# Two layers of attention and expert mixtures: dispatched tiles get their weights three ahead, the second group is counted earlier, fetches are signalled per sequence, ScalarE makes the chunk scale

## The chip, the cores and the metric

The kernel runs on one core of a Trainium2 chip. The metric is the device time of one execution in microseconds (us); less is better. It is float32 throughout.

## What is computed

Four sequences of 512 rows of 128 numbers go through four stages, each `x = layernorm(x + stage(x))`:

1. causal attention with 16 heads of 64;
2. a mixture of 8 experts (128 to 256 to 128, relu), of which each row takes its best 2;
3. a recurrent memory: the rows are seen as 4 sequences of 512 steps, and each has a memory M of 64 x 128;
4. a mixture of 8 experts (128 to 512 to 128, silu), again the best 2 of each row, with biases and a two-layer router.

The third stage is one long dependence:

```
def step(M, kv):
    k_t, v_t = kv
    v_pred = einsum('bf,bfd->bd', k_t, M)
    surprise = norm(v_t - v_pred)
    M = M + eta * surprise * outer(k_t, v_t)
    return _ln2(M)        # normalised over all 64 x 128 numbers
```

The fourth one is, for each row n, `y = x + sum_e w[n, e] * (silu(x @ we1[e] + be1[e]) @ we2[e] + be2[e])`, with w zero outside the two chosen experts.

## The kernel before

Five instruction streams are written out by hand, one for each engine, and they meet only at semaphores; the order in each stream is the order of the code.

**Stages in time.** Attention and the first mixture take the first 640 us. Then the memory scan runs (632 to 1354 us), then the last stage.

**The scan.** The recurrence is done in 32 chunks of 16 steps, for the four sequences at once on four partitions. A step works on tiny tiles. VectorE's `add_linear(t)` makes `level` from `partial` and w, `turn_slopes(t)` corrects the slopes (L1412), `carry_eps(t)` and `clamp(t + 1)` make y and the squared step, `add_square` makes the next `partial`. ScalarE makes w (a root, L1837) from y, and tau of the next step (a root, L1845). Into steps 3, 4 and 5 of each chunk VectorE also puts the chunk's scale rho: a reciprocal at step `RHO_STEP` = 3 (L1471), then `rho[0]` (L1473) and the 4x4 diagonal `rho_diag` (L1474), then the square `rho[1]` (L1477, recorded on the line of the helper `tt`, L1209). The diagonal goes to TensorE (L782 and L834), the square is used at the chunk's end (L1490). ScalarE does the chunk's copies out of PSUM and the scaling of the memory between its roots. TensorE makes the tables of the next chunk beside this.

**The last stage.** Sequence 0 goes through all 8 experts densely (`hidden_tiles(u)` and `expert_out(u)` on TensorE, `keep_hidden(u)` on ScalarE, `add_expert(u)` on VectorE); experts 0 to 3 (`DENSE_FIRST` = 4) stand before the dispatched tiles and 4 to 7 behind them. Sequences 1 to 3 are dispatched: `rank(g)` counts with matmuls how many rows chose each expert, `place_tokens(g)` on VectorE gives each row its two slots and each tile of 128 slots its expert, `scatter(g)` on GpSimd writes the rows to their slots in device memory (one indirect DMA for each 128 rows and choice), `load_slots(g)` on SP brings them back in expert order. Group 0 is sequence 1 (15 tiles), group 1 is sequences 2 and 3 (23 tiles), 38 tiles in all.

A tile n takes these steps, in a loop on each engine:

- VectorE `copy_weights(n)`: a register load of the tile's expert number, then a copy of that expert's first weights (128x512) into a ring of three places `w1_ring` (kept in `tR`). It waits until the hidden part of tile n - 3 is done.
- TensorE `slot_hidden(n)`: four matmuls (the profile records eight) against the ring's place; before every fourth tile the rows of four tiles are transposed (`slots_to_columns`).
- ScalarE `keep_slot_hidden(n)`: four silu instructions.
- TensorE `slot_out(n)`: a register load and four matmuls with the second weights, into one of two banks. TensorE's order is `slot_hidden(n + 2)`, then `slot_out(n)`.
- VectorE `keep_slots(n)`: copies the result to `y_ring`; SP stores four at a time.

In VectorE's loop the turn n is `copy_weights(n + 2)`, then extra work of some turns (among it `place_tokens(1)` at turn 2), then `keep_slots(n)`. On TensorE extra work hangs on a turn by the table `AFTER_OUT`: `rank(1)` behind `slot_out(1)`, and bias and gate matmuls at others. SP's queue in this stage is: loads of group 0, stores of the first two quads of tiles, loads of group 1, further stores. GpSimd's queue is: scatters of groups 0 and 1, then `bring_back` (gathers of the results, 8 a sequence: sequence 1, later 2 and 3) and the small powers for the layernorms. `add_choice(b, k)` on VectorE adds the fetched results of sequence b; it waits on `came_back` of its group.

Lines: L782 and L834 use `rho_diag`; L959 and L970 are the dense matmuls, L983 the transposes of rows, L999 the hidden part and L1014 the out part of a tile, L911 to L916 `rank`; L1611 and L1618 are the weight copy and the result copy; L1209 and L1212 are the helpers `tt` and `stt`.

Of the kernel before, what the change touches and what calls it, by code (L numbers as in the profile page):

```python
# [5 lines left out]
def seq_postln_kernel(nc, ins, out, scratch):  # L6
# [12 lines left out]
    ALU = mybir.AluOpType  # L19
# [6 lines left out]
    ST = S // P  # L26
# [40 lines left out]
    with ExitStack() as ctx:  # L67
# [57 lines left out]
        with ExitStack() as A:  # L125
# [59 lines left out]
            rho_diag = sb("rho_diag", [B, B], scope=A)  # L185
            rho_rep = sb("rho_rep", [F, B], scope=A)
# [62 lines left out]
        mem_loaded, k_low, k_exped, kv_kept, q_done, q_kept, T_staged, gram_done, gram_kept = map(  # L249
            sem, "mem_loaded k_low k_exped kv_kept q_done q_kept T_staged gram_done gram_kept".split())  # L250
        rms_T, k_done, v_done, v_kept, k_made, kT_done, kT_kept, vT_done, vT_kept, q_low, q_exped = map(
            sem, "rms_T k_done v_done v_kept k_made kT_done kT_kept vT_done vT_kept q_low q_exped".split())
# [6 lines left out]
        partial_made, slope_ready, rescaled, rho_made, rho_out, rho_kept, mem_scaled, wT_done, wT_kept = map(  # L259
            sem, "partial_made slope_ready rescaled rho_made rho_out rho_kept mem_scaled wT_done wT_kept".split())  # L260
# [8 lines left out]
        memT_done, memT_kept, mw_done, mw_kept, mo_done, mo_kept = map(  # L269
            sem, "memT_done memT_kept mw_done mw_kept mo_done mo_kept".split())  # L270
# [10 lines left out]
        came_back = [sem(f"came_back{g}") for g in range(len(GROUPS))]  # L281
# [22 lines left out]
        AFTER_OUT = {1: ("rank", 1), 2: ("gateT", 0), 4: ("bias", 1), 6: ("be", 0), 8: ("gateT", 1), 9: ("be", 1), 10: ("gateT", 2),  # L304
# [164 lines left out]
        def _(pool):  # L469
# [58 lines left out]
            def bring_back(g, b):  # L528
                for st in range(ST):
                    i = b * ST + st  # L530
                    for k in range(2):
                        pool.indirect_dma_start(back[b][k][:, st, :], None, scratch[f"y{g}"],  # L532
                                                bass.IndirectOffsetOnAxis(ap=slot_u[:, k, i - ST:i - ST + 1], axis=0)).then_inc(came_back[g], 16)
# [24 lines left out]
        def _(pe):  # L558
# [203 lines left out]
            for c in range(NCH):  # L762
# [20 lines left out]
                if c == NCH - 1:  # L783
# [7 lines left out]
                    m.then_inc(memT_done, 1)  # L791
                    pe.wait_ge(memT_kept, 1)
# [250 lines left out]
            expert_out(3)  # L1043
            slots_to_columns(0)
            slot_hidden(0)
            slot_hidden(1)
            for n in range(NS):
# [3 lines left out]
                if what == "rank":  # L1051
                    rank(which)
# [13 lines left out]
        def _(dve):  # L1066
# [78 lines left out]
            def memory_inputs(b, at):  # L1145
# [30 lines left out]
                if at == 4:  # L1176
                    dve.wait_ge(k_done, b + 1)
                    dve.tensor_scalar(flat(k_exp[:, :, :]), banks[5][:, 0:ST * F], 0.0, None, ALU.min).then_inc(k_low, 1)
                    dve.wait_ge(q_done, b + 1)
                    dve.tensor_scalar(q_exp[:, :], banks[4][0:F, :], 0.0, None, ALU.min).then_inc(q_low, 1)  # L1180
                if at == 5:
                    dve.wait_ge(k_exped, b + 1)
                    dve.wait_ge(kT_done, b)
                    stt(flat(k_rows[:, :, :]), banks[5][:, 0:ST * F], 0.0, flat(k_exp[:, :, :]), ALU.max, ALU.add).then_inc(k_made, 1)
                    dve.wait_ge(q_exped, b + 1)
# [179 lines left out]
            dve.sem_inc(tabs_made, 1)  # L1365
# [10 lines left out]
            for c in range(NCH):  # L1376
# [85 lines left out]
                for t in range(CH):  # L1462
# [25 lines left out]
                dve.wait_ge(T_made, n0 + CH)  # L1488
                last = level[:, VAR:NR:TAU_SQ[1] - VAR]
# [545 lines left out]
```

## Time and profile before

| | us |
|---|---|
| median of 3 runs | 1596.53 (1595.54 to 1596.73) |
| the profiled execution | 1595.52 |
| its span on the core | 1593.5 |
| TensorE busy | 1132.1 (71%) |
| VectorE busy | 1070.0 (67%) |
| ScalarE busy | 836.2 (52%) |
| GpSimd busy | 355.4 (22%) |

The times of the rows are from the start of the span. Busy shares are means over very different stages, so they don't say what bounds the time; a stage is read from its own window and from the waits inside its loop. PE is TensorE, PEld its weight loads, DVE VectorE, ACT ScalarE, POOL GpSimd, SP the queue that issues most DMAs; PEldq and DVEq are the sequencers in front of an engine. In the timeline a group of like instructions is one row with its count (x8), and square brackets give the idle time before it and what ended it. The granted clock 1.00 is 2.4 GHz, 0.50 is 1.2 GHz.

### The profile page before, as it was taken

What the parts mean: (1) busy time and instruction counts of PE and PEld (TensorE: products, weight loads), DVE (VectorE), ACT (ScalarE), POOL (GpSimd) and SP (SyncE); (2) the same over time, 40 slices, a digit from 0 to 9 for tenths busy, and PEclk for the clock granted to TensorE, in tenths of its full rate; (3) what the DMA queues carried; (4) which work ended last, traced back from release to release, by engine and by line L of the source; (5) the groups of instructions that cost most, each with busy time, mean ns of one, the idle gap of its engine ahead of it and who ended that gap; (6) DMA issues with size and microseconds to landing.
All of it is one profiled execution on the core that took longest, in us unless ns stands there. A gap on an engine that the chain in (4) does not pass through costs nothing.

```text
span 1593.5 us, 28505 instructions
## 1 busy us (share of the span) xinstructions
PE 1132.1 (71%) x8460; PEld 797.1 (50%) x8460; DVE 1070.0 (67%) x5316; ACT 836.2 (52%) x2596; POOL 355.4 (22%) x358
## 2 busy tenths in 40 slices
PE   7999999999989951555655565556555654897666
PEld 3665666656667741333433343334333433586554
DVE  3555555556365448888889988998898888442224
ACT  3655655555523431666566656665666566334332
POOL 4675766766420010000000000000000000122104
PEclk9999999999999985555555555555555555799998
DMA  4000000000001133300000000000000000012111
GB/s 167 2 1 1 1 1 2 1 2 1 7 1 37 37 71 98 118 8 7 8 7 8 7 9 7 7 7 9 7 7 8 9 7 3 1 44 80 32 32 47
DMA packets 50377, 36.20 MB, mean 23 GB/s; under 512 B 26784, under 2 KB 46120, under 8 KB 49456
## 3 DMA queue, kind: packets, MB, share of 16 engines
q1 hardware_dynamic: 47728, 30.92, 6.8%
q0 software_dynamic: 1536, 3.15, 0.6%
q8 instruction: 69, 1.13, 0.3%
q14 instruction: 84, 0.69, 0.1%
q10 hardware_dynamic: 960, 0.31, 0.1%
HBM read 18.91 MB, written 13.97 MB: 21 GB/s over the span
## 4 chain that ended last, share of the span: by engine, by line
DVE 43%; PE 10%; issue 4%; POOL 2%; ACT 2%; DMA 1%; DVEq 1%; SPq 1%; POOLq 0%; ACTq 0%
DVE level L1212 12%; DVE partial L1212 8%; DVE slope L1212 7%; DVE step_w L1212 4%; DVE y L1212 4%; PE bank L999 2%; PE bank L1014 2%; PE bank L849 2%; PE bank L840 1%; PE bank L959 1%; POOL now L532 1%; POOL scratch_slots L525 1%; ACT tau L1845 1%; DVE tR L1611 1%; PE bank L970 1%
## 5 line engine op out<-in xcount | busy, mean ns | idle before, releaser
L477 POOL TENSOR_SCALAR probs<-probs,row_stats 128x512 f32<-128x512 f32 (+3 forms) x256 | 273.5, 1083 | 142.9 <-DVE row_stats L1225 142.8
L1837 ACT ACTIVATE w<-level,y 4x2 f32<-4x2 f32 x512 | 151.7, 296 | 210.6 <-DVE y L1212 189.6
L1722 ACT ACTIVATE probs<-masked,row_stats 128x512 f32<-128x512 f32 (+3 forms) x256 | 141.6, 554 | 166.1 <-DVE row_stats L1118 165.3
L1845 ACT ACTIVATE tau<-w,partial,slope 4x1 f32<-4x1 f32 x480 | 185.0, 386 | 80.1 <-DVE partial L1212 38.3
L512 POOL TENSOR_TENSOR rho<-level,neg_half 4x1 f32<-4x1 f32 x1 | 0.5, 538 | 752.2 <-DVE level L1490 752.2
L1212 DVE SCALAR_TENSOR_TENSOR slope<-now,w,slope 4x270 f32<-4x270 f32 (+14 forms) x480 | 150.1, 313 | 11.3 <-ACT slope L1852 10.7
L814 PE MATMUL bank<-kg_all,mem 64*128 64x32 f32 x248 | 59.2, 400 | 123.6 <-ACT mem L1825 123.6
L1212 DVE SCALAR_TENSOR_TENSOR level<-slope,w,partial 4x36 f32<-4x36 f32 (+15 forms) x512 | 117.1, 229 | 24.4 <-DVE partial L1212 2.2
L1212 DVE SCALAR_TENSOR_TENSOR partial<-now,step_w,level 4x36 f32<-4x36 f32 (+15 forms) x512 | 116.8, 228 | 17.1
L1118 DVE CUSTOM_DVE_ANT_0 masked<-bank,mask 128x512 f32<-128x512 f32 (+3 forms) x256 | 114.9, 486 | 7.6 <-PE bank L587 6.5
L814 PEld LDWEIGHTS bank<-kg_all,mem 64*128 64x128 f32 x248 | 55.1, 324 | 126.8 <-ACT mem L1825 126.8
L587 PE MATMUL bank<-qk_pair 64*128 64x256 f32 (+3 forms) x512 | 105.6, 489 | 13.2 <-DVE row_stats L1118 12.3
L1212 DVE SCALAR_TENSOR_TENSOR level<-now,level 4x2 f32<-4x2 f32 (+1 forms) x514 | 104.4, 203 | 3.9 <-DMA lin_tab<-scratch_r 3.8
L614 PE MATMUL bank<-probsT,v_pair 128*64 128x128 f32 x1280 | 98.4, 283 | 0.0
L600 PE MATMUL bank<-ident,probs 128*128 128x128 f32 x640 | 96.7, 281 | 0.8 <-POOL probs L477 0.8
L1212 DVE SCALAR_TENSOR_TENSOR y<-level,tau 4x1 f32<-4x1 f32 x481 | 96.7, 201 | 0.0
L1212 DVE SCALAR_TENSOR_TENSOR step_w<-level,tau 4x1 f32<-4x1 f32 x481 | 96.5, 201 | 0.0
L1111 DVE COPY qk_pair<-bank 128x512 f32<-128x512 f32 x64 | 43.8, 684 | 78.2 <-PE bank L574 78.2
L614 PEld LDWEIGHTS bank<-probsT,v_pair 128*64 128x64 f32 x1280 | 67.3, 136 | 55.2 <-issue 26.6
L1133 DVE SCALAR_TENSOR_TENSOR x_rows<-bank,gate,x_rows 128x128 f32<-128x128 f32 x128 | 36.0, 344 | 69.5 <-PE bank L661 66.6
L1940 ACT ACTIVATE gram<-bank,k_rows 128x128 f32<-128x128 f32 x152 | 43.3, 370 | 74.5 <-PE bank L999 74.4
L600 PEld LDWEIGHTS bank<-ident,probs 128*128 128x128 f32 x640 | 69.6, 141 | 18.2 <-issue 12.1
(311 smaller groups left out, 2440.3 us busy)
## 6 DMA issues: line engine op xcount, KB each, us to landing
scratch_gram<-gram SPq DMA_DIRECT2D x3, 768.0 KB, 4.0
weights<-in_W SPq DMA_DIRECT2D x2, 1024.0 KB, 12.9
weights<-in_we SPq DMA_DIRECT2D x1, 2048.0 KB, 8.4
spare<-in_we SPq DMA_DIRECT2D x1, 2048.0 KB, 13.0
scratch_y<-vT_all SPq DMA_DIRECT2D x8, 256.0 KB, 2.3
scratch_slots<-gm_rows SPq DMA_DIRECT2D x1, 1472.0 KB
now<-tab SPq DMA_DIRECT2D x32, 45.2 KB
now<-scratch_slots SPq DMA_DIRECT2D x5, 256.0 KB, 4.1
```

What stands on the lines that cost most here:

```text
L477: pool.tensor_scalar(probs[:, i % SLOTS, hh, 0:W], probs[:, i % SLOTS, hh, 0:W], row_stats[:, i % 8, hh, 2:3], None, ALU.mult).then_inc(pr ...
L587: pe.matmul(s_bank[(2 * i + hh) % 3][:, 0:(qt + 1) * P], qk_pair[rows, n % 2, 0, qt * P:(qt + 1) * P], qk_pair[rows, n % 2, 1, 0:(qt + 1) ...
L600: t = pe.transpose(t_bank[use % 2][:, at + k * P:at + (k + 1) * P], probs[:, i % SLOTS, hh, k * P:(k + 1) * P], ident[:, :])
L614: m = pe.matmul(pv_bank[hh * E_DIM:(hh + 1) * E_DIM, qt * P:(qt + 1) * P], v_pair[:, n % 3, k, hh * E_DIM:(hh + 1) * E_DIM], probsT[:, n % ...
L814: m = pe.matmul(banks[0][:, b * b32:(b + 1) * b32], mem[:, b, :], kg_all[:, c + 1, b, :], start=True, stop=True)
L1111: dve.tensor_copy(dst, proj_bank[:, :]).then_inc(proj_kept, 1)
L1118: dve.tensor_tensor_reduce(out=masked[:, i % 2, hh, 0:W], in0=s_bank[u % 3][:, 0:W], in1=mask[:, S - W:S], scale=-0.125, scalar=3.0e38, op ...
L1212: return dve.scalar_tensor_tensor(out=out, in0=a, scalar=scalar, in1=c, op0=op0, op1=op1)
L1722: act.activation(probs[:, i % SLOTS, hh, 0:W], masked[:, i % 2, hh, 0:W], ACT.Exp, bias=row_stats[:, i % 8, hh, 0:1], scale=-1.0, accum_ou ...
L1837: act.activation(w[:, :, t:t + 1], level[:, 2 * t + 1:2 * t + 2].unsqueeze(1).to_broadcast([B, 2, 1]), ACT.Sqrt, bias=y[:, t:t + 1], scale ...
L1845: act.activation(tau[:, t + 1:t + 2], w[:, 0, t:t + 1], ACT.Sqrt, bias=partial[:, new:new + 1], scale=slope[:, half, t, new:new + 1]).then ...
L1940: s = act.activation(hid_ring[:, n % 3, ft * P:(ft + 1) * P], banks[n % 3][:, ft * P:(ft + 1) * P], ACT.Silu, bias=slot_bias[:, g, ft, j:j ...
```

## The change

VectorE copies the weights of three tiles before the loop, and turn n then copies those of tile n + 3. `rank(1)` stands behind `expert_out(3)` on TensorE, ahead of the first transposes of rows, and `place_tokens(1)` stands behind `add_expert(3)` on VectorE, ahead of the loop. Each of sequences 1 to 3 has its own `came_back` semaphore, and `add_choice(b, 0)` waits for the eight gathers of its own sequence. In the scan the reciprocal stays on VectorE; ScalarE squares it (`rho[1]`) and scales a constant diagonal `start_diag` by it, both at step 3 behind its root, and VectorE's use at the chunk's end waits for them. `rho[0]` is no longer made in the scan. Some pairs of semaphores become one with other counts.

```diff
@@ places, scale and semaphores
+            start_diag = sb("start_diag", [B, B], scope=A)
...
-        came_back = [sem(f"came_back{g}") for g in range(len(GROUPS))]
+        came_back = {b: sem(f"came_back{b}") for b in (1, 2, 3)}
...
-        AFTER_OUT = {1: ("rank", 1), 2: ("gateT", 0), 4: ("bias", 1), ...
+        AFTER_OUT = {2: ("gateT", 0), 4: ("bias", 1), ...
@@ GpSimd, bring_back(g, b)
-                                                ...).then_inc(came_back[g], 16)
+                                                ...).then_inc(came_back[b], 16)
@@ TensorE, memory transpose of the last chunk
-                    m.then_inc(memT_done, 1)
-                    pe.wait_ge(memT_kept, 1)
+                    m.then_inc(vw_done, 1)
+                    pe.wait_ge(vw_kept, 2)
@@ TensorE, before the dispatched tiles
             expert_out(3)
+            rank(1)
             slots_to_columns(0)
...
                 slot_out(n)
                 what, which = AFTER_OUT[n] if n in AFTER_OUT else ("", 0)
-                if what == "rank":
-                    rank(which)
@@ VectorE, end of the tables
-            dve.sem_inc(tabs_made, 1)
+            dve.tensor_scalar(start_diag[:, :], ident[0:B, 0:B], START_TAU, None, ALU.mult).then_inc(tabs_made, 1)
@@ VectorE, scan step
                     if t == RHO_STEP:
-                        counted(dve.reciprocal(rho[:, 2:3], tau[:, RHO_STEP:RHO_STEP + 1]))
-                    if t == RHO_STEP + 1:
-                        counted(dve.tensor_scalar(rho[:, 0:1], rho[:, 2:3], START_TAU, None, ALU.mult))
-                        dve.tensor_scalar(rho_diag[:, :], ident[0:B, 0:B], rho[:, 2:3], START_TAU, ALU.mult,
-                                          ALU.mult).then_inc(rho_made, 1)
-                    if t == RHO_STEP + 2:
-                        counted(tt(rho[:, 1:2], rho[:, 0:1], rho[:, 0:1], ALU.mult))
+                        dve.reciprocal(rho[:, 2:3], tau[:, RHO_STEP:RHO_STEP + 1]).then_inc(rho_inverted, 1)
...
                 dve.wait_ge(T_made, n0 + CH)
+                dve.wait_ge(rho_made, c + 1)
                 last = level[:, VAR:NR:TAU_SQ[1] - VAR]
@@ VectorE, add_choice(b, k)
                 if k == 0:
-                    g = 0 if b == 1 else 1
-                    dve.wait_ge(came_back[g], 2 * len(GROUP_TILES[g]) * 16)
+                    dve.wait_ge(came_back[b], 2 * ST * 16)
@@ VectorE, dispatched tiles
             choose(3)
-            copy_weights(0)
-            copy_weights(1)
+            for n in range(3):
+                copy_weights(n)
             add_expert(3)
+            place_tokens(1)
             for n in range(NS):
-                copy_weights(n + 2)
-                if n == 2:
-                    place_tokens(1)
+                copy_weights(n + 3)
@@ ScalarE, scan step (after tau of step t + 1)
+                    if t == RHO_STEP:
+                        act.wait_ge(rho_inverted, c + 1)
+                        if c == 0:
+                            act.wait_ge(tabs_made, 3)
+                        act.activation(rho[:, 1:2], rho[:, 2:3], ACT.Square, scale=START_TAU)
+                        act.activation(rho_diag[:, :], start_diag[:, :], ACT.Copy, scale=rho[:, 2:3]).then_inc(rho_made, 1)
@@ VectorE and ScalarE, memory_inputs (the waits become 2 * b + 1 and 2 * b + 2)
-  k_low, q_low / k_exped, q_exped
+  kq_low / kq_exped
```

## Rows read from the trace of the kernel before

**Rows 1.** windows of the span: engine busy us (instructions), granted TensorE clock, DMA

```profile
700.00:1310.00 610.00, 342.74 (x2840) 239.23 (x2839) 546.42 (x3077) 379.90 (x1314) 0.00 (x0) 0.50 0.03 8
...
1413.30:1460.30 47.00, 37.30 (x276) 33.76 (x275) 16.53 (x50) 21.42 (x63) 15.35 (x16) 0.93 0.22 67
1460.30:1549.80 89.50, 60.13 (x460) 53.85 (x461) 24.38 (x75) 32.56 (x107) 8.70 (x9) 1.00 0.10 30
...
1578.10:1593.50 15.40, 0.00 (x0) 0.00 (x0) 10.70 (x50) 0.00 (x0) 3.05 (x3) 0.63 0.14 52
```

**Rows 2.** the page's chain of waits, share by engine

```profile
DVE 43%; PE 10%; issue 4%; POOL 2%; ACT 2%; DMA 1%; DVEq 1%; SPq 1%; POOLq 0%; ACTq 0%
```

**Rows 3.** timeline, steps 3 to 5 of one chunk: start, duration, engine, line, out<-in

```profile
997.52 0.14 DVE L1471 RECIPROCAL rho<-tau 4x1 f32<-4x1 f32 x1
...
997.95 0.30 ACT L1837 ACTIVATE w<-level,y 4x2 f32<-4x2 f32 x1 [0.53 <-DVE y L1212]
998.08 0.23 DVE L1212 SCALAR_TENSOR_TENSOR partial<-now,step_w,level 4x28 f32<-4x28 f32 x1
...
998.35 0.23 DVE L1212 SCALAR_TENSOR_TENSOR level<-slope,w,partial 4x28 f32<-4x28 f32 x1
...
998.80 0.13 DVE L1473 TENSOR_SCALAR rho<-rho 4x1 f32<-4x1 f32 x1
...
998.99 0.20 DVE L1212 SCALAR_TENSOR_TENSOR level<-now,level 4x2 f32<-4x2 f32 x1
...
1000.18 0.14 DVE L1209 TENSOR_TENSOR rho<-rho 4x1 f32<-4x1 f32 x1
...
1000.25 0.20 DVE L1212 SCALAR_TENSOR_TENSOR level<-now,level 4x2 f32<-4x2 f32 x1
```

**Rows 4.** groups by line, ScalarE, 700 to 1310: busy us, mean ns, idle before

```profile
L1825 ACT ACTIVATE mem<-bank,rho_rep 64x128 f32<-64x128 f32 x108 | 37.5, 347 | 0.9
...
L1882 ACT ACTIVATE prods<-qg 128x64 f32<-128x64 f32 x27 | 6.4, 238 | 0.0
```

**Rows 5.** timeline of one dispatched tile, then TensorE's register loads

```profile
1541.53 1.13 PE L999 MATMUL bank<-vT_all,tR 128*128 128x128 f32 x8 [1.35 <-DVE tR L1611]
...
1542.50 1.09 PE L1014 MATMUL bank<-spare,gram 128*128 x8
...
1543.62 0.29 DVE L1618 COPY vT_all<-bank 128x128 f32<-128x128 f32 x1 [2.24 <-PE bank L1014]
...
1544.37 0.43 DVE L1611 COPY tR<-weights 128x512 f32 x1 [0.45 <-issue]
...
1544.94 1.13 PE L999 MATMUL bank<-vT_all,tR 128*128 128x128 f32 x8 [1.35 <-DVE tR L1611]
...
L1007 PEldq TENSOR_LOAD <-weight_at x38: 297/300/613, 1416.1 to 1547.9; - x38
```

**Rows 6.** timeline around rank(1); a window; a step of the chain; group 1's start

```profile
1412.29 0.19 DVE L1086 TENSOR_TENSOR either<-hot 128x32 f32<-128x32 f32 x1
...
1423.93 2.64 PE L916 MATMUL bank<-either,gm_rows 128*128 128x8 f32 x16
...
1428.98 0.96 POOL L525 DMA_INDIRECT scratch_slots<-x_rows,slot_u  x1 [23.09 <-DVE slot_u L1581]
...
1426.00:1428.00 2.00, 2.00 (x10) 2.00 (x11) 1.22 (x6) 0.00 (x0) 0.00 (x0) 0.50 0.00 0
...
1447.94 2.75 DMA scratch_slots<-x_rows,slot_u
...
1460.34 0.66 PE L983 MATMUL bank<-ident,now 128*128 128x128 f32 x4 [1.10 <-DMA now<-scratch_slots]
```

**Rows 7.** timeline of the end, VectorE

```profile
1574.64 2.31 DVE L1212 SCALAR_TENSOR_TENSOR x_rows<-now,k_rows,x_rows 128x128 f32<-128x128 f32 x8 [6.09 <-DMA now<-scratch_y,slot_u]
...
1578.39 1.13 DVE L1212 SCALAR_TENSOR_TENSOR x_rows<-bank,gate,x_rows 128x128 f32<-128x128 f32 x4
...
1589.26 1.11 DVE L1524 TENSOR_SCALAR x_rows<-x_rows,mv,rstd 128x128 f32<-128x128 f32 x4 [1.12 <-POOL rstd L541]
```

More of the change, by code:

```diff
@@ L248, in seq_postln_kernel @@
             sem, "logits_done logits_kept shifted gate_exp gate_made".split())
[L249 to L252, printed above, removed]
+        mem_loaded, kq_low, kq_exped, kv_kept, q_done, q_kept, T_staged, gram_done, gram_kept = map(
+            sem, "mem_loaded kq_low kq_exped kv_kept q_done q_kept T_staged gram_done gram_kept".split())
+        rms_T, k_done, v_done, v_kept, k_made, kT_done, kT_kept, vT_done, vT_kept = map(
+            sem, "rms_T k_done v_done v_kept k_made kT_done kT_kept vT_done vT_kept".split())
         rows_sent, gram_sent, consts_ready, tab_chain, tab_pool, eta_set = map(
@@ L302, in slotT_of @@
             return slotT[:, q % 5, at * P:(at + 1) * P]
-        AFTER_OUT = {1: ("rank", 1), 2: ("gateT", 0), 4: ("bias", 1), 6: ("be", 0), 8: ("gateT", 1), 9: ("be", 1), 10: ("gateT", 2),
+        AFTER_OUT = {2: ("gateT", 0), 4: ("bias", 1), 6: ("be", 0), 8: ("gateT", 1), 9: ("be", 1), 10: ("gateT", 2),
                      11: ("be", 2), 12: ("gateT", 3), 20: ("be", 3)}
@@ L1177, in memory_inputs @@
                     dve.wait_ge(k_done, b + 1)
-                    dve.tensor_scalar(flat(k_exp[:, :, :]), banks[5][:, 0:ST * F], 0.0, None, ALU.min).then_inc(k_low, 1)
+                    dve.tensor_scalar(flat(k_exp[:, :, :]), banks[5][:, 0:ST * F], 0.0, None, ALU.min).then_inc(kq_low, 1)
                     dve.wait_ge(q_done, b + 1)
-                    dve.tensor_scalar(q_exp[:, :], banks[4][0:F, :], 0.0, None, ALU.min).then_inc(q_low, 1)
+                    dve.tensor_scalar(q_exp[:, :], banks[4][0:F, :], 0.0, None, ALU.min).then_inc(kq_low, 1)
                 if at == 5:
-                    dve.wait_ge(k_exped, b + 1)
+                    dve.wait_ge(kq_exped, 2 * b + 1)
                     dve.wait_ge(kT_done, b)
                     stt(flat(k_rows[:, :, :]), banks[5][:, 0:ST * F], 0.0, flat(k_exp[:, :, :]), ALU.max, ALU.add).then_inc(k_made, 1)
-                    dve.wait_ge(q_exped, b + 1)
+                    dve.wait_ge(kq_exped, 2 * b + 2)
                     stt(qT[:, b * S:(b + 1) * S], banks[4][0:F, :], 0.0, q_exp[:, :], ALU.max, ALU.add).then_inc(q_kept, 1)
@@ L1761, in memory_inputs @@
                 if at == 5:
[L1762 to L1765 removed]
+                    act.wait_ge(kq_low, 2 * b + 1)
+                    act.activation(k_exp[:, :, :], k_exp[:, :, :], ACT.Exp).then_inc(kq_exped, 1)
+                    act.wait_ge(kq_low, 2 * b + 2)
+                    act.activation(q_exp[:, :], q_exp[:, :], ACT.Exp).then_inc(kq_exped, 1)
                     act.wait_ge(v_done, b + 1)
@@ L1868, in _ @@
                     if t == 7 + B and c == NCH - 1:
-                        act.wait_ge(memT_done, 1)
-                        act.activation(flat(memT[:, :, :]), banks[5][:, 0:B * F], ACT.Copy).then_inc(memT_kept, 1)
+                        act.wait_ge(vw_done, 2)
+                        act.activation(flat(memT[:, :, :]), banks[5][:, 0:B * F], ACT.Copy).then_inc(vw_kept, 1)
                     if t == 6 + B and c < NCH - 1:
```

14 lines of the change are left out of this document (5 added, 9 removed).

## Prediction

> **What bounds the kernel now.** I read the windows first, cut at the stages [rows 1], then the chain of waits [rows 2], then the timeline inside one step of each long loop [rows 3, 5]. From 700 to 1310 us VectorE is busy 546 of 610 us: this is the scan over 32 chunks of 16 steps, and the chain puts 43% of the span on VectorE. In the dispatched tiles (1413.3 to 1549.8 us) nobody is full: TensorE is busy 60 of the last 89.5 us, VectorE 24, ScalarE 33. A stretch in which no engine is full goes round a loop of waits, and that loop is what the change cuts.
>
> **Step 1, the chunk scale.** In each chunk three small VectorE instructions go: the scale of rho and the diagonal at step 4, the square at step 5. VectorE issues in order without a break there, so they are worth the distance to the next start behind them [rows 3]: 998.80 to 998.99 is 0.19 for the scale and the diagonal, 1000.18 to 1000.25 is 0.07 for the square; sum 0.26 us. The reciprocal stays. 32 chunks: 8.3 us, all on the path. The root for the next step (0.39 us on ScalarE, started with the step) ends before the shortened VectorE row reaches it, so it doesn't take over.
> ScalarE gets two instructions between its root at step 3 and the root w of step 4. It can start when the reciprocal is over (997.52 + 0.14, plus about 0.04 of signal: 997.70); w started at 997.95. What is queued behind them is w itself, and VectorE's level instruction waits for w. There is a little slack: w ends at 998.25, level starts at 998.35, and it waits for partial as well (998.08 + 0.23 = 998.31) [rows 3]. With 0.04 for a signal w may slip by about 0.06. The trace has no 4x1 square and no 4x4 copy scaled by a pointer. Bound above: the square as long as the 128x64 one (0.24) and the copy as the scaled 64x128 one (0.35) [rows 4], without overlap: w would start at 998.29, 0.34 late, 0.28 after slack, x32 = 9.0 us, which eats the gain and 0.7 more. Below: nothing (they fit before 998.01). I take 0.02 a chunk, 0.6 us, since both are much smaller than the rows and such instructions follow each other closer than they last. Step 1: -7.7 us, between -8.3 and +0.7.
> The Trainium skill (ScalarE: Activation LUTs, section What ACT_TABLE_LOAD costs) gives 186 ns plus 0.83 ns an element for an instruction with immediates, 93 ns more for a pointer operand, and 93 ns of overlap back to back. [...] By it w would start near 997.99, inside the slack, and the step would be -8.3 us.
> The diagonal is ready about a microsecond earlier and TensorE, which waited for it, runs its side products earlier; those already end long before they are used. The merged semaphores (k and q, memory transpose) change no order: nothing. The start diagonal is one small instruction once: under 0.3 us, nothing.
>
> **Step 2, the second group counted with the dense half.** Today rank(1) runs in the tile loop: its matmuls end at 1426.6 (1423.93 + 2.64), the first of 16 scatters starts 2.4 us later, the last at 1447.94, landed at 1450.7, and TensorE starts on group 1 at 1460.34 after the loads [rows 6]. In the new order rank(1) stands behind expert_out(3), which ends at 1413.1, just ahead of the boundary 1413.3 of [rows 1] where the first tile's rows are transposed now. Its input `either` is ready at 1412.5 [rows 6], so it doesn't wait. It has 32 matmuls; at 0.117 us each (53.85 us for 461 weight loads, [rows 1]) 3.7 us: it ends at 1416.9. VectorE has by then done the three weight copies (0.75 us each with the register load, 1412.5 to 1414.8) and add_expert(3) (a dense add is 1.1 us, [rows 7]), so place_tokens(1) follows at once, and the first scatter starts at 1419.3 instead of 1428.98. GpSimd has nothing else to do by then: the first group is in use from 1413.3 on. SP takes the loads behind two stores of results; the second needs tile 7, which at the new pace is kept near 1440, just ahead of the landing at 1441.0. So group 1 is loaded at 1450.8: -9.5 us. What it costs is that tile 0 starts 3.7 us later; TensorE gets through tiles 0 to 12 by about 1446 to 1449 (11 outs and 13 hidden parts, transposes and biases at 0.117 us a matmul, and 0.2 us a tile), so it waits 2 to 5 us and this delay is covered. The step lives on step 3: with tiles of 2.5 us TensorE would come to group 1 near 1453 (worth 7 us), and at today's 3.4 it is worth no more than today's wait for these loads, 1.1 us [rows 6].
>
> **Step 3, weights three tiles ahead.** The loop today is, in [rows 5]: hidden part 1541.53, out part 1542.50, its end frees VectorE's copy of the result at 1543.62 (0.29), then the register load of the tile's expert and the weight copy at 1544.37 (0.43), and only then the next hidden part at 1544.94: 3.41 us a tile. The weight copy stands behind the copy of a result it has nothing to do with. With the copy one tile earlier the next hidden part finds its weights there. The ring has three places and the copy waits for the hidden part that used the place, long over. What is late next is TensorE itself: all the matmuls between 1460.3 and 1549.8 are 53.85 us of weight loads [rows 1], for 25 tiles with their transposes and biases, against 89.5 us now. Two things add to this. VectorE's own loop, result copy to next weight copy finished, is 1544.37 + 0.43 - 1543.62 = 1.18 us, plus signals about 1.5 from the end of an out part; TensorE needs the copy 1.82 us after it, so 0.3 us of slack, which the other VectorE work (0.7 to 1.5 us at eight of the tiles) sometimes uses up. And TensorE's register load, 0.30 us and at times 0.61 [rows 5], is now hidden only behind matmuls already queued. I take 0.2 us a tile for both, 5.1 us: 59 us instead of 89.5, -30.5 us. Bounds: no gap, 54 us (-35.5); hidden and out parts strictly one after the other with their ends and a register load uncovered, 1.13 + 1.09 + 0.61 = 2.8 us a tile, 71 us plus 4 for transposes (-14.5). ScalarE (1.14 us of silu a tile, 0.6 per four tiles) stays under this pace.
>
> **Step 4, one signal per sequence.** Today VectorE idles 6.09 us until all 16 gathers of sequences 2 and 3 have landed, then adds sequence 2 and takes its statistics (1574.64 to 1578.39) and works on, with short breaks only, to 1590.4 [rows 7]. Sequence 2's eight gathers end eight times 1.26 us earlier (spacing of the 16 scatters, 18.96 / 15, [rows 6]), at 1564.5, so its 3.75 us fit into the idle time. Behind that VectorE is bound by the landing of sequence 3 (1574.6) and TensorE's end (1578.1, [rows 1]), both before it needs them. -3.8 us; bounds 0 and -5.
>
> **Sum.** -7.7 - 9.5 - 30.5 - 3.8 = -51.5 us. The profiled execution took 1595.5 us (span 1593.5), so 1544.0; the median of the runs is 1.0 above it: 1545 us.
>
> **Rivals.**
> (a) The tile loop becomes another loop, not TensorE's. For: TensorE's register load takes up to 0.61 us, and VectorE has 0.3 us of slack. Against: the out part starts 0.97 us after the hidden part in [rows 5], so a load of 0.3 us is covered now. At 2.5 us a tile, 25 x 0.45 = 11 us less gain and 2.5 less of step 2: 1559 us.
> (b) The copy in front doesn't help since TensorE waits for the result copy anyway (two output banks), pace as now: only steps 1 and 4 and 1.1 us of step 2 remain: 1584 us. Against: the out part two tiles back is what it needs, 3 us old.
> (c) The chunk scale on ScalarE delays w: the upper bound above, 1545 + 8 = 1553 us. The row for it is the missing overlap; against it the close spacing.
> (d) The clock. Through 1426 to 1428 us the granted clock is 0.50, that is 1.2 GHz, after the narrow matmuls of rank(1), with TensorE busy throughout [rows 6]. The new wait of 2 to 5 us ahead of group 1 may do it too: some 25 matmuls at 0.20 instead of 0.117 us, +2 us and on to 1548. The Trainium skill (TensorE: Matmul & The Clock Gate, section Part 1: The HAM clock gate) says that after an idle stretch the array starts again at half rate; the first tiles of group 1 would then pay these 2 us, and the 0.50 row shows that level in this kernel.
> (e) Slower: the clock falls with rank(1) and stays at 1.2 GHz through the dispatched tiles. 736 matmuls (276 + 460, [rows 1]) at 0.20 us (10 in 2 us, [rows 6]) are 147 us, and 0.2 x 38 of gaps, 155 against 136.5 now: +18.5, minus the 11.5 of steps 1 and 4: 1603 us. It decides from about nine tenths of the stretch at 1.2 GHz (51.5 of gain turn into 7 of loss). Against: the tiles keep TensorE fuller than now, and now the mean is 0.93 and 1.00 [rows 1].
>
> **Chances.** Forecast, with (d)'s 2 us inside it, 0.64; (a) 0.20; (c) 0.06; (b) 0.07; (e) 0.03. Range for eight in ten: 1538 (step 3 with almost no gap, and step 1 whole) to 1560 (just past (a)). A change is told from none at about 0.2%, 3.2 us: faster 0.96, the same 0.01, slower 0.03.
>
> **What would show it.** In the scan: no rho_diag on VectorE, a chunk of 22.6 us instead of 22.8, w of step 4 starting within 0.06 us of where it did relative to the reciprocal. In the tiles: weight copies ahead of the result copy, hidden parts with no wait for tR, hidden to hidden near 2.1 us, VectorE and ScalarE again idle on TensorE; first scatter of group 1 about 6 us after expert_out(3), TensorE waiting 2 to 5 us for the loads of group 1. At the end: the adds of sequence 2 before the last gather. The prediction fails if tiles stay above 2.5 us, if w slips by more than 0.1 us, or if the clock row of the tiles shows 0.5.

## The result, and the profile after

| | before | after |
|---|---|---|
| median, us | 1596.03 (1594.84 to 1596.73, 4 runs) | 1543.86 (1541.48 to 1545.09, 4 runs) |
| the profiled execution | 1595.52 | 1543.36 |
| its span | 1593.5 | 1541.3 |

The ratio is 0.9672, with a 95% interval of 0.9655 to 0.9689: 52 us, 3.3%, faster. The forecast was 1545. On another chip, beside the experiments, the same kernel gave 0.9646 [0.9631, 0.9661], a median of 1540.86 against 1597.40. The two intervals overlap.

**By stage.** The windows of the profile after (engine busy in us with instructions, in the order PE, PEld, DVE, ACT, POOL; then granted TensorE clock, DMA share, GB/s): the attention, the scan from its first reciprocal to its last, the tiles of group 0 (behind `rank(1)`), the tiles of group 1, the end.

```profile
20.00:400.00 380.00, 367.34 (x2842) 236.92 (x2838) 207.51 (x818) 218.60 (x663) 257.99 (x241) 0.98 0.01 1
636.30:1338.00 701.70, 397.85 (x3260) 275.98 (x3258) 626.42 (x3474) 446.75 (x1575) 0.00 (x0) 0.50 0.06 16
...
1413.40:1447.60 34.20, 31.81 (x244) 30.18 (x244) 14.83 (x44) 21.51 (x63) 15.85 (x16) 0.90 0.31 92
1447.60:1501.60 54.00, 53.50 (x458) 51.99 (x459) 23.85 (x74) 32.58 (x107) 9.05 (x9) 1.00 0.17 49
1501.60:1541.30 39.70, 28.33 (x163) 20.48 (x161) 16.50 (x72) 10.99 (x16) 18.41 (x19) 0.90 0.17 52
```

The row to read is the one from 1447.60. It answers to the third window of [rows 1]: 459 weight loads in the trace (461 before), 54.0 us instead of 89.5, and now TensorE's loads fill 51.99 of them. In the page's chain of waits TensorE's share rises from 10% [rows 2] to 13%, and VectorE's stays at 43%. The main reading doesn't rest on these shares: they also change with the way that the chain takes through the earlier stages, and e1_copies below has 42% for TensorE.

**One tile.** Timeline around one dispatched tile after (start, duration, engine, line, out<-in; in brackets the idle time before and what ended it), with the clock at 1.00:

```profile
1465.13 1.06 PE L1000 MATMUL bank<-vT_all,tR 128*128 128x128 f32 x8
...
1465.63 0.47 DVE L1606 COPY tR<-weights 128x512 f32 x1 [0.45 <-issue]
...
1466.02 1.06 PE L1015 MATMUL bank<-spare,gram 128*128 x8
...
1466.91 1.06 PE L1000 MATMUL bank<-vT_all,tR 128*128 128x128 f32 x8
...
1467.18 0.29 DVE L1613 COPY vT_all<-bank 128x128 f32<-128x128 f32 x1 [1.09 <-PE bank L1015]
```

Against [rows 5]: hidden part to hidden part is 1466.91 - 1465.13 = 1.78 us, where it was 3.41, and the `[1.35 <-DVE tR ...]` ahead of the hidden part is gone (the prediction expected 2.1 us a tile). VectorE now waits for TensorE (1.09 us before the result copy). TensorE's register load still stands ahead of each out part, and no gap shows there: 0.89 us from hidden to out, 0.89 from out to hidden. TensorE's waits over the whole of 1447.6 to 1501.6 (us in total, times, longest) are three:

```profile
PE bank L984 <- DMA now<-scratch_slots: 1.6, 1, 1.6
PE bank L1015 <- issue: 0.3, 1, 0.3
PE bank L1000 <- DVE tR L1606: 0.2, 1, 0.2
```

**Group 1's rows.** Timeline after, around `rank(1)` and around group 1's start, answering to [rows 6]:

```profile
1411.58 1.93 PE L917 MATMUL bank<-either,gm_rows 128*128 128x8 f32 x16
...
1413.37 0.63 PE L984 MATMUL bank<-ident,tab 128*128 128x128 f32 x4
...
1414.69 3.78 PE L1000 MATMUL bank<-vT_all,tR 128*128 128x128 f32 x16 [0.69 <-ACT vT_all L1930]
...
1415.92 0.96 POOL L526 DMA_INDIRECT scratch_slots<-x_rows,slot_u  x1 [13.33 <-DVE slot_u L1576]
...
1435.39 0.96 POOL L526 DMA_INDIRECT scratch_slots<-x_rows,slot_u  x1 [0.30 <-issue]
...
1438.20 0.29 DVE L1613 COPY vT_all<-bank 128x128 f32<-128x128 f32 x1 [1.04 <-PE bank L1015]
...
1438.52 0.36 SPq L448 DMA_DIRECT2D scratch_y<-vT_all  x1
1438.93 4.64 SPq L442 DMA_DIRECT2D now<-scratch_slots  x6
...
1447.62 0.66 PE L984 MATMUL bank<-ident,now 128*128 128x128 f32 x4 [1.62 <-DMA now<-scratch_slots]
1448.12 1.06 PE L1000 MATMUL bank<-vT_all,tR 128*128 128x128 f32 x8
```

`rank(1)` ends at 1413.4, the first scatter starts 2.5 us later (1428.98 before), and group 1 starts at 1447.62 instead of 1460.34. TensorE's wait there is 1.62 us by the matmuls, 1.91 by the weight loads. The 3.78 us for sixteen matmuls at 1414.69 are a piece at the lower clock, told below. The loads of group 1 (1438.93) start right behind the store of the second quad of tiles (1438.52), which starts right behind the copy of tile 7's result (1438.20): here TensorE's tiles decide when the loads go out, not the scatters. In the chain of waits of this profile the steps ahead of these loads are TensorE's tiles and this store.

**One chunk's scale.** Timeline after, steps 3 to 5, answering to [rows 3]:

```profile
976.27 0.14 DVE L1471 RECIPROCAL rho<-tau 4x1 f32<-4x1 f32 x1
...
976.45 0.20 ACT L1852 ACTIVATE rho<-rho 4x1 f32<-4x1 f32 x1 [0.28 <-DVE rho L1471]
976.47 0.20 DVE L1212 SCALAR_TENSOR_TENSOR y<-level,tau 4x1 f32<-4x1 f32 x1
976.56 0.28 ACT L1853 ACTIVATE rho_diag<-start_diag,rho 4x4 f32<-4x4 f32 x1
...
976.75 0.28 ACT L1830 ACTIVATE w<-level,y 4x2 f32<-4x2 f32 x1
...
977.13 0.23 DVE L1212 SCALAR_TENSOR_TENSOR level<-slope,w,partial 4x28 f32<-4x28 f32 x1
```

From 636.3 to 1338.0 there are 31 chunk periods: 22.635 us each. Before, the reciprocals ran from 632.1 to 1340.1: 22.839.

**The end.** Timeline after, VectorE, answering to [rows 7]:

```profile
1519.38 1.13 DVE L1212 SCALAR_TENSOR_TENSOR x_rows<-bank,gate,x_rows 128x128 f32<-128x128 f32 x4 [5.88 <-PE bank L971]
1520.43 2.31 DVE L1212 SCALAR_TENSOR_TENSOR x_rows<-now,k_rows,x_rows 128x128 f32<-128x128 f32 x8
...
1526.39 1.13 DVE L1212 SCALAR_TENSOR_TENSOR x_rows<-bank,gate,x_rows 128x128 f32<-128x128 f32 x4 [2.14 <-PE bank L971]
...
1528.46 2.31 DVE L1212 SCALAR_TENSOR_TENSOR x_rows<-now,k_rows,x_rows 128x128 f32<-128x128 f32 x8
```

Sequence 2's adds now stand at 1520.43, inside VectorE's idle time between two dense experts, and the wait of 6.09 us for the last gather is gone; the dense experts of TensorE are what VectorE waits for.

**The account of the two profiled executions**, in us: attention +4.5 (the last matmul with `wqT` starts at 401.6 instead of 397.1, in code that the change doesn't touch); from there to the scan -0.3; scan -6.3; scan to the end of `expert_out(3)` -1.2; from there to group 1's start -9.4 (47.2 to 37.8, `rank(1)` inside both); group 1 -35.4 (89.4 to 54.0); end -4.1 (43.8 to 39.7). Sum -52.2.

### The profile page after: what moved, and what is told of

The parts are those of the page before. It is cut to its first block, busy times and chain, and to the rows that moved or that the text cites. A ratio compares the mean times of both kernels' runs of the same rounds, so it can differ in the third digit from the quotient of the medians.

```text
span 1541.3 us, 28506 instructions
## 1 busy us (share of the span) xinstructions
PE 1130.9 (73%) x8460; PEld 800.2 (52%) x8460; DVE 1062.2 (69%) x5221; ACT 845.1 (55%) x2660; POOL 356.2 (23%) x358
## 4 chain that ended last, share of the span: by engine, by line
DVE 43%; PE 13%; issue 3%; ACT 2%; DMA 1%; SPq 0%; DVEq 0%; ACTq 0%; POOLq 0%; POOL 0%
DVE level L1212 12%; DVE partial L1212 8%; DVE slope L1212 8%; DVE step_w L1212 5%; DVE y L1212 4%; PE bank L1000 2%; PE bank L960 2%; PE bank L1015 2%; PE bank L971 2%; PE bank L850 2%; PE bank L841 1%; ACT tau L1838 1%; DVE xw L1209 1%; DVE prods L1212 1%; DVE spread L1209 1%
## 5 line engine op out<-in xcount | busy, mean ns | idle before, releaser
L1111 DVE COPY qk_pair<-bank 128x512 f32<-128x512 f32 x64 | 43.8, 684 | 80.5 <-PE bank L575 80.5
L588 PEld LDWEIGHTS bank<-qk_pair 64*128 64x128 f32 x512 | 39.2, 187 | 72.6 <-issue 41.5
```

What stands on the lines that cost most here:

```text
L588: pe.matmul(s_bank[(2 * i + hh) % 3][:, 0:(qt + 1) * P], qk_pair[rows, n % 2, 0, qt * P:(qt + 1) * P], qk_pair[rows, n % 2, 1, 0:(qt + 1) ...
L1111: dve.tensor_copy(dst, proj_bank[:, :]).then_inc(proj_kept, 1)
```

## The experiments

Each was timed beside runs of the kernel before, in three series, each on one chip. The medians of before were 1596.23 (19 runs), 1598.49 (7 runs) and 1597.40 (17 runs). "Alone" means on the kernel before.

**e1_copies: step 3 alone.**

```
-            copy_weights(0)
-            copy_weights(1)
+            for n in range(3):
+                copy_weights(n)
...
-                copy_weights(n + 2)
+                copy_weights(n + 3)
```

> The kernel before with the weight copies three tiles ahead and nothing else of the change. Theory A (the weight copy in VectorE's queue was the whole loop of the tiles, and the move of rank(1) only starts group 1 earlier): hidden to hidden falls from 3.4 to about 1.8 us in group 1, where the stretch from group 1's first transpose to the last out part takes 54 to 55 us instead of 89.5; but rank(1) runs behind out part 1, so the scatters of group 1 start about 8 us later than in the changed kernel and TensorE waits about 8 us for its rows. Sum: 1596 - 35 - 1 = about 1560 us. Theory B (the move of rank(1) and place_tokens(1) out of the loop is what freed it): pace stays above 2.5 us, 1580 us or more.

Measured: 1562.74, ratio 0.9802 [0.9776, 0.9828], -33.5 us by the medians and -31.6 by the ratio. From group 1's start to the last out part 56.1 us. TensorE's timeline, and the window behind it (columns as in the windows above):

```profile
1459.91 1.12 PE L983 MATMUL bank<-ident,now 128*128 128x128 f32 x4 [10.35 <-DMA now<-scratch_slots]
1460.82 1.91 PE L999 MATMUL bank<-vT_all,tR 128*128 128x128 f32 x8
1462.53 1.76 PE L1014 MATMUL bank<-spare,gram 128*128 x8
```

```profile
1460.00:1464.00 4.00, 4.00 (x19) 4.00 (x20) 0.00 (x0) 1.74 (x5) 0.00 (x0) 0.50 0.00 0
```

The weight copy was the tile's bound, as the first part of the account says. The tiles of group 0 gain little in the end: TensorE gets to group 1 early and waits 10.35 us for its rows, so that the stretch from `expert_out(3)` to group 1 falls only from 47.2 to 44.2 us. After that wait the granted clock is 0.50, that is 1.2 GHz, for some 4 us, and this costs the 2.1 us by which 56.1 is above the 54.0 of the whole change. That is the mechanism of rival (d), at a wait six times as long as the 1.62 us of the whole change.

**e2_rank: step 2 alone.**

```
-        AFTER_OUT = {1: ("rank", 1), 2: ...
+        AFTER_OUT = {2: ...
             expert_out(3)
+            rank(1)
             slots_to_columns(0)
...
             add_expert(3)
+            place_tokens(1)
             for n in range(NS):
-                if n == 2:
-                    place_tokens(1)
```

> The kernel before with rank(1) and place_tokens(1) ahead of the tile loop and nothing else. Theory A: the rows of group 1 are there 9 us earlier, but TensorE gets to them no earlier at 3.4 us a tile; worth today's wait of 1.1 us and the place_tokens chain that no longer stands in VectorE's turn 2: 1592 to 1596 us. Theory B (the early start of group 1 is a gain by itself, as the 9.5 us of the prediction's step 2 would have it): 1587 us.

Measured: 1597.73, ratio 1.0012 [0.9997, 1.0026]: nothing that can be told from before. The trace shows why. Group 1 starts at 1461.1, right behind TensorE's own work (the first three rows are VectorE's copy of tile 7's result, SP's store of the second quad and the loads of group 1):

```profile
1449.98 0.29 DVE L1617 COPY vT_all<-bank 128x128 f32<-128x128 f32 x1 [1.61 <-PE bank L1014]
1450.30 0.36 SPq L447 DMA_DIRECT2D scratch_y<-vT_all  x1
1450.70 3.48 SPq L441 DMA_DIRECT2D now<-scratch_slots  x6
...
1460.65 0.60 PE L935 MATMUL bank<-ident,gate 128*8 128x128 f32 x4
...
1461.09 0.60 PE L983 MATMUL bank<-ident,now 128*128 128x128 f32 x4
...
1462.17 1.13 PE L999 MATMUL bank<-vT_all,tR 128*128 128x128 f32 x8 [0.48 <-DVE tR L1610]
```

TensorE doesn't wait for the rows any more. It comes from `expert_out(3)` to group 1 in 48.1 us, with `rank(1)` inside, where it took 47.2 before: at 3.4 us a tile there is nothing to gain but today's wait of 1.1 us. Why it even takes 0.9 us longer isn't shown; behind `rank(1)` the clock stood low for some 7 us. Nor are the rows loaded earlier. The last scatter is issued at 1438.40 instead of 1447.94, but SP issues the loads at 1450.70, as before: they stand behind the store of the second quad of tiles, and tile 7's result is only copied at 1449.98. The pace of the tiles holds the early count back on both ways, through TensorE's queue and through SP's.

**e4_copies_rank: steps 2 and 3 together.** The diffs of both.

> The kernel before with both the weight copies three ahead and the early rank(1). Theory A: both together give what neither gives alone: group 1 starts 9.4 us earlier and its tiles take 54 us: 1596 - 9.4 - 35.2 = 1551.5 us. If the two parts simply add up, this is the sum of their separate gains; if they need each other, it is 5 to 8 us more than that sum.

Measured: 1554.55, ratio 0.9734 [0.9705, 0.9762], -41.7 us. Alone the two parts give -33.5 and +1.5, together 9.7 more than that sum. Group 1 starts at 1454.4 behind a wait of 2.12 us, and takes 54.2 us to its last out part. The two figures answer different questions. The 9.7 us are what the two parts are worth beyond their sum; what the early count adds to the copies is the difference between e4 and e1, 8.2 us by the medians and 10.9 by the ratios. By the stages of the two traces it is 9.6: the stretch from `expert_out(3)` to group 1 takes 36.5 us instead of 44.2, and group 1's tiles 1.9 us less, as the clock doesn't fall behind the shorter wait. So the early count is worth 8 to 11 us, and only beside the faster tiles: each part removes the wait that hides the other.

**e3_scale: step 1 alone.** The ScalarE block and the removed VectorE instructions of the change:

```
-                        counted(dve.reciprocal(rho[:, 2:3], ...))
-                    if t == RHO_STEP + 1: ... (rho[0] and rho_diag)
-                    if t == RHO_STEP + 2: ... (rho[1])
+                        dve.reciprocal(rho[:, 2:3], ...).then_inc(rho_inverted, 1)
...
+                    if t == RHO_STEP:
+                        act.wait_ge(rho_inverted, c + 1)
+                        act.activation(rho[:, 1:2], rho[:, 2:3], ACT.Square, scale=START_TAU)
+                        act.activation(rho_diag[:, :], start_diag[:, :], ACT.Copy, scale=rho[:, 2:3]).then_inc(rho_made, 1)
```

> The kernel before with the chunk scale on ScalarE and nothing else. Theory A: the chunk falls from 22.84 to 22.64 us, 0.20 times 32 = 6.5 us: 1589.5 us. Theory B (the earlier diagonal also helps TensorE's side and the chunk's end): more than 8 us: 1588 us or less. Theory C (the front of the kernel pays for it, as the changed kernel's profile is 4 us later at the scan's start): 1593 us with the scan's start near 636 us.

Measured: 1590.93 (10 runs), ratio 0.9961 [0.9945, 0.9977], that is -6.2 us [-8.8, -3.7] by the ratio (-5.3 by the medians). The scan takes 701.2 us instead of 708.0, a chunk 22.619 instead of 22.839.

**v1_late_scale: the ScalarE block one step later,** on the kernel after. It takes the two instructions from in front of w of step 4.

```
-                    if t == RHO_STEP:
+                    if t == RHO_STEP + 1:
                         act.wait_ge(rho_inverted, c + 1)
```

> The changed kernel with ScalarE's square and diagonal one step later, behind its root at step 4. Theory A (the 0.05 us that the scan's chunk is short of the expected 0.26 comes from w of step 4, which starts 0.04 us later behind the two instructions): w of step 4 starts 0.24 us after y again, level 0.64 us after y instead of 0.66, and the chunk falls from 22.635 to 22.61 us or a little less. Theory B (the shortfall is somewhere else, as in VectorE's own row): the chunk stays at 22.63 us. In time under 1 us, not to be told in the runs; the chunk of the trace decides.

Measured: 1543.66, ratio 0.9658 [0.9632, 0.9684]; the chunk 22.594, 0.041 less than after. Timeline of the same steps in this kernel:

```profile
976.53 0.20 DVE L1212 SCALAR_TENSOR_TENSOR y<-level,tau 4x1 f32<-4x1 f32 x1
...
976.76 0.30 ACT L1830 ACTIVATE w<-level,y 4x2 f32<-4x2 f32 x1 [0.53 <-DVE y L1212]
...
977.17 0.23 DVE L1212 SCALAR_TENSOR_TENSOR level<-slope,w,partial 4x28 f32<-4x28 f32 x1
...
977.46 0.18 ACT L1852 ACTIVATE rho<-rho 4x1 f32<-4x1 f32 x1
```

w starts 0.23 us behind y here and 0.28 in the kernel after; level follows y by 0.64 here and by 0.66 there. So the block in front of w costs 0.02 us at that place. In the chunk it is 0.04 between these two traces, 1.3 us in all, but traces of the same scan code differ by about 0.02: the five with the block at step 3 (e3, v2 and v4 below, the kernel after twice) lie between 22.619 and 22.635, the three with it at step 4 (v1, and v3 and r_both below) between 22.594 and 22.610. By the means the block costs 0.03 us a chunk, 0.9 us in all. The times of whole runs don't reach so far.

**v2_first_quad: TensorE waits for group 1's first four tiles alone,** on the kernel after.

```
-                                     ...).then_inc(slots_in[g], 16)
+                                     ...).then_inc(first_in if g == 1 and j0 == 0 else slots_in[g], 16)
...
-                if j0 == 0:
-                    pe.wait_ge(slots_in[g], 16 * sum(1 for x in QUADS if x[0] == g))
+                if g == 1 and j0 == 0:
+                    pe.wait_ge(first_in, 16)
+                elif j0 == 0 or g == 1 and j0 == 4:
+                    pe.wait_ge(slots_in[g], 16 * (sum(1 for x in QUADS if x[0] == g) - g))
```

> The changed kernel, but TensorE waits for the first four tiles' rows of group 1 on a semaphore of their own, and for the five other loads only ahead of the second quad. Theory A (what TensorE waits for ahead of group 1 is the last of six loads issued 0.8 us apart): the wait of 1.9 us goes, 1542 us. Theory B (all six loads land together, since they share the DMA engines): the wait stays above 1 us and the time at 1544 us.

Measured: 1541.48, ratio 0.9638 [0.9621, 0.9655]. TensorE's timeline at group 1's start:

```profile
1447.53 0.60 PE L938 MATMUL bank<-ident,gate 128*8 128x128 f32 x4
1447.96 0.60 PE L988 MATMUL bank<-ident,now 128*128 128x128 f32 x4
```

The wait is gone: from the first tile's transposes to group 1's are 32.5 us instead of 34.2. That is 1.7 us in the trace, and its ratio overlaps the one of the change. The trace alone doesn't prove the gain either: the same stretch takes 32.6 us in v1, which doesn't have this edit, because the clock stays low behind `rank(1)` for some 3.5 us there and some 7 in the kernel after and in v2.

**v3_both, and then r_after and r_both in one series.** v1 and v2 together on the kernel after; r_after is the kernel after, unchanged.

> The changed kernel with both: the scale's instructions a step later and the first quad's own semaphore. If both theories A hold, 0.7 + 1.9 = 2.6 us less than the changed kernel: about 1541.5 us. If neither, 1544 us.

> The changed kernel again, beside the next one on the same chip, as its comparison: 0.967 of before.

> The changed kernel with the scale a step later and the first quad's own semaphore, again, beside the changed kernel on the same chip. Theory A (the chunk's 0.04 us and the wait for the last of the six loads are both on the path): 2 to 3 us less than the changed kernel beside it, a ratio to before lower by 0.0015 to 0.002. Theory B (the difference of the first comparison was the clock after rank(1), which falls for 2 to 6 us as it happens): within 1 us of it.

Measured: v3_both 1540.07, 0.9640 [0.9623, 0.9657]; r_after 1540.86, 0.9646 [0.9631, 0.9661]; r_both 1539.63, 0.9645 [0.9630, 0.9661]. In the traces the two edits take 0.8 to 1.3 us off the scan and leave no wait ahead of group 1 (29.3 and 31.6 us from the first transposes, after 34.2 and 33.9; v3's 29.3 is also the one trace of these in which the clock doesn't fall behind `rank(1)`). Beside the kernel after itself the difference is 1.2 us between the medians, with equal ratios, so it can't be told from nothing. I would keep both edits for what the traces show, and claim no time for them.

**v4_double_copy: more work for VectorE in each tile,** on the kernel after, to size its slack. The added copy (64x512) makes nothing that is used.

```
+                link(dve.tensor_copy(qT[:, 0:F2], weights[0:F, 0:F2]))
                 dve.tensor_copy(w1_ring[:, n % 3, :], weights[:, ds(at, F2)]).then_inc(w1_copied, 1)
```

> The changed kernel with one more VectorE copy (64x512 into a tile that is dead by then, waited for to its end) ahead of each weight copy; its result is used nowhere. Theory A (VectorE's loop from an out part's end to the next weight copy's end has only about 0.3 us of slack against TensorE's 1.79 us a tile): the extra 0.5 us lengthens the loop beyond it, and as this loop spans two tiles the pace goes to about 1.93 us, 0.15 x 38 = 5 to 6 us more: 1549 us. Theory B (VectorE is far off the path now, being busy 24 of 54 us): no change, 1544 us. Theory C (every instruction of VectorE's loop is on the path, as before the change): 0.5 x 38 = 19 us: 1563 us.

Measured: 1549.01, ratio 0.9698 [0.9682, 0.9714]; group 1 takes 58.8 us, 4.8 more. Its window, and TensorE's longest waits in it:

```profile
1446.40:1505.20 58.80, 55.01 (x459) 52.38 (x460) 33.55 (x97) 32.66 (x107) 8.92 (x9) 1.00 0.15 45
```

```profile
PE bank L1000 <- DVE tR L1607: 2.8, 4, 0.9
```

VectorE has 9.7 us more to do (33.55 against 23.85) and the stretch grows by half of that. Most tiles without other VectorE work hide the extra 0.42 us (hidden parts at 1465.56 and 1467.34, 1.78 us apart, as before the edit); the last ones don't quite (1496.51, 1498.46 and 1500.42, 1.95 us apart). What shows most are the waits for the weight copy, and the two longest (0.67 and 0.90 us) stand at 1485.36 and 1488.31, where VectorE also adds a fetched sequence and takes its statistics. The slack of VectorE is one number in an ordinary tile and none in these. The time is the 1549 us that was expected, but not by the even pace of 1.93 us a tile behind it.

**e5_fetch: step 4 alone.**

```
-        came_back = [sem(f"came_back{g}") for g in range(len(GROUPS))]
+        came_back = {b: sem(f"came_back{b}") for b in (1, 2, 3)}
...
-                    dve.wait_ge(came_back[g], 2 * len(GROUP_TILES[g]) * 16)
+                    dve.wait_ge(came_back[b], 2 * ST * 16)
```

> The kernel before with one fetch signal a sequence and nothing else. Theory A: in every kernel without it the stretch from the last out part to the end of the span is 43.6 to 43.8 us, with it 39.6 to 39.7; so 4.1 us less than before, and the adds of sequence 2 start about 10 us earlier, with add_expert(5) done. Theory B (the earlier adds hold up the dense adds of experts 6 and 7): less than 2 us.

Measured: 1593.81 (12 runs), ratio 0.9977 [0.9963, 0.9992], that is -3.7 us [-5.9, -1.3]. From the last out part to the end 39.6 us instead of 43.8. VectorE's timeline has the adds of sequence 2 directly behind a dense expert, as in the kernel after:

```profile
1570.58 1.13 DVE L1212 SCALAR_TENSOR_TENSOR x_rows<-bank,gate,x_rows 128x128 f32<-128x128 f32 x4 [5.88 <-PE bank L970]
1571.62 2.31 DVE L1212 SCALAR_TENSOR_TENSOR x_rows<-now,k_rows,x_rows 128x128 f32<-128x128 f32 x8
```

## Why the prediction was right

The forecast, 1545, and the measured median, 1543.9, are closer than the steps deserve. The steps as measured in the trace, against the sum:

| | predicted | measured |
|---|---|---|
| step 1, chunk scale | -7.7 | -6.3 (31 periods; e3: -6.2) |
| step 2, early rank | -9.5 | -9.4 (e4 less e1: -8.2) |
| step 3, weight copies | -30.5 | -35.4 (e1: -33.5) |
| step 4, fetch signal | -3.8 | -4.1 (e5: -3.7) |
| sum | -51.5 | -55.2 |

The -9.4 is the whole stretch from `expert_out(3)` to group 1, in which the two steps can't be parted: e1 takes 3.0 us off it by the copies alone.

**Step 3 is the term that was mis-sized.** Its mechanism was right: with the copy a tile earlier the loop is TensorE's. But I added 0.2 us a tile for the register load and for VectorE's other work, and the trace has 54.0 us, the lower bound of "no gap". TensorE's register load runs behind matmuls already queued in nearly every tile (one gap of 0.3 us). The slack of VectorE was 0.3 us an ordinary tile by my working; v4 takes 0.42 us more there and most ordinary tiles keep their pace (1.78 us), so in these it was above that. I had charged all of it to all tiles. Where VectorE has other work as well there is in fact none left (waits of 0.18 us after, 0.67 to 0.90 in v4).

**Why the total agreed all the same.** The 4.9 us that step 3 gave beyond the forecast are met by 4.5 us lost in the attention, whose code is unchanged and whose granted clock has a mean of 0.98 there. The last matmul with `wqT` starts between 397.1 and 403.5 us in the profiled executions of the kernel before, e1, e2, e4 and e5, whose code is identical up to it, so this is a difference between executions. Over all thirteen traces it goes with the clock granted from 20 to 400 us: 397.1 at 1.00 (the kernel before), 397.9 to 400.6 at 0.99, 401.6 to 403.5 at 0.98. The profile of before happens to be the one with the fastest attention. In the series with five runs of the kernel after, the gain by the medians is 56.5 us, close to the 55.2 of the steps. What was right is therefore the account and not the last microsecond of the total.

**Step 1.** 0.26 us a chunk were expected of VectorE and 0.02 taken off for w. The chunk gained 0.204. Of the missing 0.04, most is in the place of the block: moved behind w (v1, v3, r_both), the chunk loses another 0.03. The term for w's delay should have been 0.03 to 0.06, not 0.02. What failed is the slack: w starts 0.48 us behind the reciprocal's start instead of 0.43, less than the 0.06 that was said to be free, and yet `level` starts 0.86 behind it instead of 0.83. At most 0.02 us was free. Rival (c), with 0.28 a chunk, is out. The trace has the two unknown instructions now: the Square lasts 0.20 us, the scaled Copy 0.28, the second starts 0.11 behind the first, and w starts 0.19 behind the Copy. An estimate from the figures of the Trainium skill (ScalarE: Activation LUTs, section What ACT_TABLE_LOAD costs) is 187 and 282 ns for them, and with its overlap of 93 ns w would follow the Copy by 0.19; by that rule the trace agrees, to 15 ns. For the scaled copy of 128 elements in [rows 4] the same figures make 386 ns, and the row has 347. What the rule didn't give is what else stood there, y's signal at about 976.71, and the difference to 976.75 is the 0.04.

**Step 2** came out in most of its parts: first scatter 2.5 us behind `rank(1)` (forecast 2.4), a wait ahead of group 1 of 1.6 to 1.9 us (forecast 2 to 5), and its dependence on step 3, which e1, e2 and e4 show: no gain without it (e2), 8.2 us with it. One part came out the other way. The prediction had tile 7 kept just ahead of the landing of the last scatter; in the kernel after the loads stand behind tile 7's store. They are issued 3.54 us behind the last scatter's start (1438.93 and 1435.39), against 2.25 in v1, where the landing ends the wait.

**Step 4** as worked out; e5 shows it alone.

**The rivals.** (a), another loop at 2.5 us a tile: no, 1.78. (b), the copy doesn't help: no, and e1 shows that alone. (d), the clock after the wait ahead of group 1: not in the kernel after, where the hidden part behind the 1.62 us wait takes 1.06 us and the window's clock is 1.00; in e1, behind 10.35 us, yes, and 2.1 us dear. (e), the clock falls with `rank(1)`: it did fall, and came back. These are windows of the kernel after:

```profile
1414.00:1420.00 6.00, 5.31 (x25) 5.32 (x26) 3.01 (x12) 3.23 (x10) 3.16 (x4) 0.50 0.06 22
1420.00:1422.00 2.00, 2.00 (x16) 2.00 (x16) 0.12 (x1) 1.15 (x5) 1.70 (x2) 0.82 0.19 66
1422.00:1447.00 25.00, 23.90 (x202) 22.50 (x200) 11.28 (x31) 17.14 (x50) 10.99 (x12) 1.00 0.39 115
```

For about 7 us TensorE ran at 1.2 GHz: some 30 weight loads at 0.2 us in place of 0.117, about 2.5 us (an estimate from these rows). Not all of it reaches the end. TensorE's wait ahead of group 1 doesn't take it up, since the slow tiles also delay tile 7's store, and the loads with it. What takes it up in part is that the loads wait for the last scatter as well, so that an earlier store helps them only up to its landing. From the first transposes to group 1 are 34.2 and 33.9 us in the two traces of the kernel after, with about 7 us at the low clock, and 32.6 and 33.0 in v1 and v4, with about 3.5. The wait itself is 1.6 and 1.3 us in the former and 1.7 and 1.8 in the latter. So the longer piece costs 0.9 to 1.6 us against the shorter one, read from traces of single executions. It was not tried how to avoid it.

## What to carry to other kernels

Where a timeline goes round a loop with no engine full, ask what the first instruction of the next turn waits for and what stands ahead of *that* in its queue; a copy moved in front of an unrelated wait gave more here (35 us) than the removed instructions of the scan (6 us). A wait that hides another can't be judged by removing either one: take both away before either is thrown out, as the early count shows (nothing alone, worth 8 us or more beside the copies). Follow every queue that the later work goes through: here the loads of group 1 also stood behind a store in SP's queue. And check the unchanged stages of both traces before believing that a close total confirms the steps.

## What the runs showed of the hardware beyond that

**The clock falls at `rank(1)` in most executions and not in all.** `rank(1)` is the same 32 narrow matmuls everywhere, with TensorE busy through it. In eleven of the thirteen traces the granted clock is at 0.50 for 3 to 7 us from about there on, in e2_rank for about 7, as its window shows first. In e1_copies, where it stands between dispatched tiles, the next 6 us stand at 1.00 (second window). But the place doesn't decide it: v3_both and r_both are the same kernel, and behind `rank(1)` the first stands at 1.00 and the second at 0.54 (third and fourth window).

```profile
1417.00:1423.00 6.00, 5.32 (x27) 5.08 (x25) 3.21 (x13) 3.00 (x10) 3.02 (x3) 0.52 0.07 23
```

```profile
1427.30:1433.30 6.00, 6.00 (x56) 5.91 (x56) 4.15 (x16) 4.19 (x11) 2.72 (x3) 1.00 0.09 29
```

```profile
1416.00:1422.00 6.00, 5.31 (x48) 5.19 (x47) 3.42 (x13) 4.29 (x14) 3.05 (x3) 1.00 0.06 22
```

```profile
1412.00:1418.00 6.00, 5.32 (x27) 4.91 (x27) 3.42 (x13) 2.20 (x7) 2.87 (x3) 0.54 0.06 22
```

So one trace with or without the fall says nothing about the edit that it belongs to. The Trainium skill (TensorE: Matmul & The Clock Gate, section Part 1: The HAM clock gate) ties the low level to idle time of the array. The 10.35 us wait in e1 agrees with it. The fall at `rank(1)` has no idle time just ahead of it: in r_both the clock falls from 1409.9 on, in the middle of the narrow matmuls, with TensorE busy in full from 1403.9; in the kernel after it is 1.00 up to 1413.5 and 0.91 in the half microsecond behind, still busy. What sets it, in the narrow matmuls or elsewhere, stays open.

**A register load can be free or on the path.** On VectorE it stands ahead of most weight copies as idle time marked `issue` of about 0.45 us, before and after; before, this was a part of the tile's 3.41 us [rows 5]. The same kind of load on TensorE shows as a gap once in group 1 (0.3 us); everywhere else matmuls were queued ahead of it.
